# Two of eight experts computed for every row in pieces between routing steps, six gathered and scattered

### What does this kernel compute?

```python
S = jax.nn.sigmoid(xt @ Wg).T              # 8 x 4096
G, I = jax.lax.top_k(S, 1024)              # per expert: gates and row numbers
hid = gelu(xt[I] @ W1 + b1)                # 1024 x 512
out = (hid @ W2 + b2) * G                  # 1024 x 128
new_x = zeros(4096, 128).at[I].add(out)
```

### What was edited?

Experts 6 and 7 are no longer gathered: they are computed for all 4096 rows (8 blocks of 512 rows each), and their gate is set to zero for rows that the expert did not choose (`kept`). Experts 0 to 5 stay as they were, with 48 gathers and 48 scatters. There are thus 28 blocks where there were 16, 16 dense and 12 sparse.

- Their order is `ORDER`. Each block is cut into four pieces: piece 4i is half of the up product of block i, 4i+1 half of the down product of block i-1, 4i+2 and 4i+3 the other halves. One piece stands before the wait for the logits, one behind each of the 13 search steps and one behind the step after them, two before the first one-hot product, and so on; 28 are placed up to the lists' end and 86 follow. Pieces 1 and 3 are empty.
- The dense rows are turned from `rows`. Turns 0 and 1 stand in the last steps of attention; 2 to 5 in pieces 4, 8, 12 and 16; 6 in piece 17 and 7 in piece 20. ScalarE copies each turned block twice (`copy_x1`) and POOL forms its low part (`cut_x1`). The turns of sparse block i stand in piece 4(i-1)+1, and the turned rows are rounded by ScalarE.
- POOL's order becomes: two weight cuts after `normalise_rows(12)`, `cut_x1(0)` and `(1)` before `normalise_rows(15)`, `cut_x1(2)` to `(7)` and two weight cuts behind it, then gather 0, gather 1, and scatter(e), gather(e+2) in turn, then eight additions in the end stage. All of its loops are written out.
- Routing has three groups (expert 0, expert 1, experts 2 to 5), and VectorE multiplies by the row numbers itself.
- The up product has two banks in place of four. Dense sums are kept in `rows`: ScalarE copies expert 6's there (`keep_dense`), VectorE gates them (`gate_first`) and adds expert 7's (`give_dense`). POOL adds `rows` to what is read from `summed`, ahead of the statistics.
- `summed` is read and `out` written with 512 bytes in a run per partition and row tile, where it was 4 KB.
- SP loads six weight tiles of experts 6, 7, 0 and 1 behind group 22's transfers in attention; they were four behind the last group. x of pair 1 is loaded earlier at the start, and some first stack loads are reordered.

The diff, cut to its core ("d" is a dense block, "s" a sparse one):

```diff
-GROUPS = [(0, 2), (2, 6)]
-HOT_TILES = [16, 4]
+SPARSE, DENSE = EXPERTS - 2, (EXPERTS - 2, EXPERTS - 1)
+GROUPS = [(0, 1), (1, 1), (2, 4)]
+HOT_TILES = [16, 16, 8]
...
+ORDER = ([("d", 6, c) for c in range(6)] + [("s", 0, 0), ("s", 0, 1), ("d", 6, 6), ("s", 1, 0), ("s", 1, 1),
+         ("d", 6, 7), ("d", 7, 0), ("d", 7, 1), ("s", 2, 0), ("s", 2, 1), ("d", 7, 2), ("s", 3, 0), ("s", 3, 1),
+         ("d", 7, 3), ("d", 7, 4), ("s", 4, 0), ("s", 4, 1), ("d", 7, 5), ("s", 5, 0), ("s", 5, 1), ("d", 7, 6), ("d", 7, 7)])
+AT = {block: i for i, block in enumerate(ORDER)}
+SPARSE_BLOCKS = [block for block in ORDER if block[0] == "s"]
...
+    at = {(c - 1, 0): ("d", DENSE[0], c) for c in range(2, 6)}
+    at[(4, 1)], at[(5, 0)] = ("d", DENSE[0], 6), ("d", DENSE[0], 7)
+    for block in SPARSE_BLOCKS:
+        at[(AT[block] - 1, 1)] = block
+    return at
...
+TURN_STEP = {(BATCHES - 1) * HEADS + 36: 0, (BATCHES - 1) * HEADS + 39: 1}
...
+        ps_up, ps_turn = banks[:, 0:2], banks[:, 2]
+        ps_down = (banks[:, 4], banks[:, 7])
...
+        summed_rows = summed.rearrange("(t p) d -> p t d", p=P)
+        out_rows = out.rearrange("b s d -> (b s) d").rearrange("(t p) d -> p t d", p=P)
...
+                if g == 22:
+                    for e in DENSE:
+                        load_w1(e)
+                        load_w2(e)
...
+                    for e in range(2):
+                        load_w2(e)
...
+            for e in range(2):
+                sp.wait_ge(w1_cut, e + 1)
+                load_w1(e)
...
+            def cut_x1(c):
+                at = slice(512 * c, 512 * (c + 1))
+                pool.wait_ge(x1_full_made, c + 1)
+                g.tensor_tensor(x1T_lo[:, at], x1_full[:, c % 2], x1T_hi[:, at].bitcast(F32), ALU.subtract
+                                ).then_inc(x1_lo_made, 1)
...
+            normalise_rows(BATCHES - 4)
+            for i, e in enumerate(DENSE):
+                cut_w1(i + 1, e)
+            normalise_rows(BATCHES - 3)
+            normalise_rows(BATCHES - 2)
+            for c in range(2):
+                cut_x1(c)
+            normalise_rows(BATCHES - 1)
+            for c in range(2, QUADS):
+                cut_x1(c)
+                if c in (3, 5):
+                    cut_w1(2 + c // 2, c // 2 - 1)
...
+            pool.wait_ge(rows_stored, 32 * BATCHES)
+            gather(0)
+            gather(1)
+            for e in range(SPARSE):
+                scatter(e)
+                if e + 2 < SPARSE:
+                    gather(e + 2)
+            pool.wait_ge(dense_done, QUADS)
+            for q in range(4):
+                pool.wait_ge(f_in[q], 16)
+                for half in range(2):
+                    at = slice(QT * q + 4 * half, QT * q + 4 * half + 4)
+                    g.tensor_tensor(xc_all[:, at], xc_all[:, at], rows[:, at, 0:D], ALU.add).then_inc(f_added, 1)
...
+            def copy_x1(c):
+                act.wait_ge(turned, c + 1)
+                if c > 1:
+                    act.wait_ge(x1_lo_made, c - 1)
+                s.copy(x1T_hi[:, 512 * c:512 * (c + 1)], ps_turn)
+                s.copy(x1_full[:, c % 2], ps_turn).then_inc(x1_full_made, 1)
...
+            ROUND_AT = {0: 0, 2: 1, 4: 2, 5: 3, AT[("s", 1, 1)]: 4, AT[("d", 7, 0)]: 5}
+            for i in range(len(ORDER)):
+                for half in range(2):
+                    if half == 0:
+                        gelu(i, 0)
+                        gelu(i, 1)
+                        for part in range(2):
+                            if (i, part) in TURNS_AT:
+                                copy_turned(TURNS_AT[(i, part)])
+                    else:
+                        gelu(i, 2)
+                        gelu(i, 3)
+                if i in ROUND_AT:
+                    round_w1(ROUND_AT[i])
+                if i and ORDER[i - 1][0:2] == ("d", DENSE[0]):
+                    keep_dense(i - 1)
...
+            def turn(block):
+                kind, e, c = block
+                number = TURN_NUMBER[block]
+                if kind == "d":
+                    pe.wait_ge(rows_made, 4 * c + 4)
+                    if c:
+                        pe.wait_ge(x1_full_made, c)
+                    else:
+                        pe.wait_ge(first_free, STEPS)
+                    for a in range(4):
+                        mm = t_.transpose(ps_turn[:, a * P:(a + 1) * P], rows[:, 4 * c + a, 0:D], ident)
+                else:
+                    pe.wait_ge(taken_in[2 * (e % 2) + c], 64 * (e // 2 + 1))
+                    if number == QUADS:
+                        pe.wait_ge(x1_full_made, QUADS)
+                    else:
+                        pe.wait_ge(taken_copied, number - QUADS)
+                    for a in range(4):
+                        mm = t_.transpose(ps_turn[:, a * P:(a + 1) * P], taken[:, e % 2, 4 * c + a, 0:D], ident)
+                mm.then_inc(turned, 1)
...
+            def up(i, fs):
+                kind, e, c = ORDER[i]
+                if fs[0] == 0:
+                    if e in DENSE:
+                        pe.wait_ge(w1_cut, DENSE.index(e) + 1)
+                    elif e < 2:
+                        pe.wait_ge(w1_cut, e + 3)
+                    else:
+                        pe.wait_ge(w1_cut_too, e - 1)
+                    if kind == "d":
+                        pe.wait_ge(x1_lo_made, c + 1)
+                    else:
+                        pe.wait_ge(taken_copied, SPARSE_BLOCKS.index(ORDER[i]) + 1)
+                at = slice(512 * c, 512 * (c + 1))
+                hi, lo_ = (x1T_hi[:, at], x1T_lo[:, at]) if kind == "d" else (taken_hi[c][:], taken_lo[c][:])
+                for f in fs:
+                    if FBLK * i + f >= 2:
+                        pe.wait_ge(gelu_done, FBLK * i + f - 1)
+                    cols = slice(f * P, (f + 1) * P)
+                    t_.matmul(ps_up[:, f % 2], w1_hi[e][:, cols], hi, start=True, stop=False)
+                    t_.matmul(ps_up[:, f % 2], w1_hi[e][:, cols], lo_, start=False, stop=False)
+                    t_.matmul(ps_up[:, f % 2], w1_lo[e][:, cols], hi, start=False, stop=True).then_inc(up_full, 1)
+            def down(i, cs):
+                kind, e, c = ORDER[i]
+                if cs[0] == 0:
+                    pe.wait_ge(w2_in[e % 2 + (0 if e < SPARSE else 2)], 16 * (e // 2 + 1 if e < SPARSE else 1))
+                    pe.wait_ge(gelu_done, FBLK * i + FBLK)
+                    if i > 1:
+                        free_down(pe, i - 2)
+                for c4 in cs:
+                    for f in range(FBLK):
+                        mm = t_.matmul(ps_down[i % 2][:, c4 * P:(c4 + 1) * P], hT[:, i % 2, f, c4 * P:(c4 + 1) * P],
+                                       w2_at[e][:, f], start=(f == 0), stop=(f == FBLK - 1))
+                if cs[1] == 3:
+                    mm.then_inc(down_full, 1)
...
+            def piece(number):
+                i, part = divmod(number, 4)
+                if i == len(ORDER):
+                    if part in (0, 1):
+                        down(i - 1, (2 * part, 2 * part + 1))
+                    return
+                if part % 2 == 0:
+                    up(i, (part, part + 1))
+                elif i:
+                    down(i - 1, (part - 1, part))
+                if part < 2 and (i, part) in TURNS_AT:
+                    turn(TURNS_AT[(i, part)])
...
+            pieces(1)
...
+                t_.matmul(ps_a[:, 0:3], same_eb[:], counts[:], start=True, stop=True).then_inc(totalled, 1)
+                pieces(1)
             pe.wait_ge(vector_step, stepped.next())
             t_.matmul(ps_a[:, 0:2 * EXPERTS], ones[:], lo_hi[:].rearrange("p a e -> p (a e)"), start=True,
                       stop=True).then_inc(tensor_step, 1)
+            pieces(1)
...
+            pieces(2)
+            for group, after in ((0, 1), (1, 1)):
+                for part in range(HOT_PARTS[group]):
+                    products(group, part)
+                pieces(1)
+                numbers_of(group)
+                pieces(1)
+            for part in range(HOT_PARTS[2]):
+                products(2, part)
+                pieces(2 if part < HOT_PARTS[2] - 1 else 1)
+            numbers_of(2)
+            pieces(4 * len(ORDER) + 2)
...
+            gate_rows(BATCHES - 2)
...
+                equal(hot_b, slot_b).then_inc(ids_equal, 1)
+                equal(hot_a, slot_a)
+                dve.wait_ge(ids_equal, sum(HOT_PARTS[:group]) + part + 1)
+                these = hot_b[group][:, ts].rearrange("p t e s -> p t (e s)")
+                v.tensor_tensor(these, these, token_id[:, ts].unsqueeze(2).to_broadcast([P, HOT_TILES[group], 32 * n]), ALU.mult
+                                ).then_inc(hot_made, 1)
...
+            def copy_taken(block):
+                kind, e, hb = block
+                count = SPARSE_BLOCKS.index(block) + 1
+                dve.wait_ge(taken_hi_made, count)
```

(40 more changed lines are left out.)

522 lines of the change are left out of this document (217 added, 305 removed).

### What did one profiled run look like?

How to read it: one execution, slowest core, us unless ns; L and a number is a source line. 1 busy time by engine, 2 the same in 40 slices (tenths; PEclk the granted TensorE clock), 3 DMA queues, 4 the chain that set the end, 5 groups by cost and what they waited for, 6 DMA issues and landing times. The chain is left out here.

```text
span 573.6 us, 9967 instructions
## 1 busy us (share of the span) xinstructions
PE 421.4 (73%) x3382; PEld 320.2 (56%) x3383; DVE 318.6 (56%) x877; ACT 263.8 (46%) x551; POOL 289.1 (50%) x379
## 2 busy tenths in 40 slices
PE   5899999999999999999810157999564839392000
PEld 4677776677766676767510134899454829381000
DVE  4577676867667676787369796344222404221025
ACT  3176776767777677677700044543212304040007
POOL 9350436333243534311330057788878888777720
PEclk9999999999999999999955555899868878697555
DMA  3322123332313232230401002244525434243353
GB/s 88 74 63 74 48 59 104 86 85 67 86 52 73 67 89 63 74 78 21 114 19 37 1 6 49 57 83 76 74 48 79 65 61 57 48 38 27 32 160 147
DMA packets 44247, 37.72 MB, mean 66 GB/s; under 512 B 6216, under 2 KB 37992, under 8 KB 44200
## 3 DMA queue, kind: packets, MB, share of 16 engines
q1 hardware_dynamic: 32488, 28.18, 18.2%
q0 software_dynamic: 11264, 8.66, 11.9%
q10 hardware_dynamic: 448, 0.28, 0.2%
HBM read 13.57 MB, written 10.62 MB: 42 GB/s over the span
## 5 line engine op out<-in xcount | busy, mean ns | idle before, releaser
L1201 DVE TENSOR_REDUCE row_max<-banks 128x2 f32<-128x512 f32 x256 | 167.6, 680 | 53.9 <-PE banks L973 52.8
L780 ACT ACTIVATE probs<-banks 128x512 f32<-128x512 f32 x256 | 140.5, 596 | 45.2 <-PE banks L993 42.7
L973 PE MATMUL banks<-k_pad,q_stack 96*128 96x256 f32 x512 | 121.5, 322 | 1.9 <-DMA k_pad<-k_lo 1.9
L672 POOL DMA_INDIRECT summed<-v_flat,to_index x64 | 101.1, 1580 | 23.9 <-issue 20.6
L993 PE MATMUL banks<-q_stack,k_pad 100*128 100x256 f32 (+3 forms) x512 | 102.5, 283 | 0.0
L973 PEld LDWEIGHTS banks<-k_pad,q_stack 96*128 96x128 f32 x512 | 82.1, 197 | 20.4 <-issue 17.2
L825 ACT ACTIVATE hT_flat<-banks,b_cols 128x512 f32<-128x512 f32 x64 | 42.6, 688 | 108.3 <-PE banks L1115 107.3
L1010 PE MATMUL banks<-probs,v_flat 128*32 128x256 f32 x1024 | 81.6, 391 | 0.9
L993 PEld LDWEIGHTS banks<-q_stack,k_pad 100*128 100x128 f32 (+3 forms) x512 | 79.1, 190 | 1.6 <-issue 0.8
L658 POOL DMA_INDIRECT v_flat<-x_table,from_index x64 | 64.0, 1000 | 24.5 <-issue 23.9
L596 POOL TENSOR_SCALAR inverse<-neg_lg 128x16 f32<-128x16 f32 x16 | 4.3, 269 | 123.3 <-ACT neg_lg L772 120.4
(11 more groups left out here) (204 smaller groups left out, 609.5 us busy)
## 6 DMA issues: line engine op xcount, KB each, us to landing
q_stack<-q_hi SPq DMA_DIRECT2D x32, 128.0 KB, 3.1
w_buf<-in_L_ffn_W SPq DMA_DIRECT2D x16, 256.0 KB, 3.2
k_pad<-k_hi SPq DMA_DIRECT2D x60, 64.0 KB
x_table<-rows SPq DMA_DIRECT2D x16, 136.0 KB, 2.4
rows<-in_L_attn_x SPq DMA_DIRECT2D x8, 256.0 KB, 2.9
q_stack<-q_lo SPq DMA_DIRECT2D x16, 128.0 KB, 3.3
summed<-rows SPq DMA_DIRECT2D x16, 128.0 KB, 2.8
hT_flat<-summed SPq DMA_DIRECT2D x4, 512.0 KB, 5.4
```

What stands on the lines that cost most here:

```text
L672: g.indirect_dma_start(summed, bass.IndirectOffsetOnAxis(ap=to_index[:, side, c:c + 1], axis=0), y_out[:, side, c], None, compute_op=ALU.a ...
L780: s.activation(probs[:, h % 8], ps_second[:, h % 2], ACT.Exp, scale=SCALE).then_inc(exp_done, 1)
L973: mm = t_.matmul(ps_first[:, h % 3, i * SEQ:(i + 1) * SEQ], q_stack[0:ROWS_1, n % 2, side, t, i * P:(i + 1) * P], k_pad[0:ROWS_1, n % 2, c ...
L1201: v.tensor_reduce(row_max[:, c, 2 * t:2 * t + 2], ps_first[:, h % 3].rearrange("p (i j) -> p i j", i=2), AX, ALU.max).then_inc(first_free, 1)
```

### How long did it take before?

| | |
|---|---|
| median of 3 runs | 573.29 us |
| the profiled execution | 575.32 us, of which span 573.6 us |
| PE busy | 421.4 us (73%), mean granted clock 0.853 |
| DVE / ACT busy | 318.6 / 263.8 us |
| POOL busy | 289.1 us (50%) |
| L672, scatters | 64, 101.1 us busy, 1580 ns each |
| L658, gathers | 64, 64.0 us busy, 1000 ns each |

### Did it help?

Run time went down by 3.2%.

The changed kernel takes **554.55 us** (median of 4 runs, 554.41 to 556.5), the kernel before, measured beside it, 573.35 us (572.45 to 573.95): ratio 0.968, 95% interval 0.9659 to 0.9701, faster by 18.8 us. The forecast was 544.4 us in a range of 530 to 557. The sign and the range hold; the time is 10.1 us above the forecast. The profiled execution took 556.5 us with a span of 554.9, so its own time is 2.0 above the median, as in the kernel before. Its mean granted clock was 0.928, that of the other three executions 0.938.

A forecast was written before the change was run, and what follows sets the result against it. POOL bounded the expert stage; with 50.1 us of its calls removed, TensorE would end slightly later, at 520.3. Adding 22.7 and 1.7 gave 544.7, or 546.4 with 1.7 around the span; against the median 544.4 us, range 530 to 557.

The forecast's parts named there:

- The logits: Before the search: ScalarE's copies and POOL's first two cuts delay `normalise_rows(15)`, +2.6 us, bounds 0 and 4.
- The new wait of the first scatter: Expert stage: POOL, done with 16 gathers by 375, waits until 384.3 for block 6's result, 9.5 us.
- Search, "+3.2 us": Pieces between search steps at half clock cost 0.7, 1.6 and about 1 us, then the clock rises; bounds 1 and 12.6.
- the rule of collisions: POOL shares SBUF interfaces with VectorE and contends with instructions reading two SBUF inputs; statistics, reading one, meet none.
- Lists, "I add 2.5 us": Routing lists: three POOL cuts fall among VectorE's one-hot tiles, 2.5 us (bounds 0 and 3 x 1.3); first gather at 352.
- The end, "+1.7": End stage: first addition 1.26 us, second 0.4, reads unchanged at 4.0; later additions keep about level with VectorE.
- The bound of +3: End stage: upper bound on the added time if POOL's additions lead VectorE, +3 us.
- "TensorE is a little later": Expert stage: TensorE's 137 us end at 520.3, POOL's last scatter lands at about 519.9.
- Weight loads in attention, "I take 0": Six weight loads ahead of group 23's transfer of maxima cost 0, bounds 0 and 3 us.
- B: Rival, chance 0.18: clock at half through the search and after short gaps, 12.6 instead of 3.2 us; 554, up to 560.
- A: Rival, chance 0.2: POOL still sets the end, running from 374.8 for 130.4 us, reads 13.5 us earlier; 531 us.
- C: Rival, chance 0.04: TensorE at 1.2 GHz over the expert stage, 242 us of pieces, 105 more; about 658 us.

The follow-up runs named there:

- Run 1: The changed kernel with `cut_x1(6)` and `cut_x1(7)` moved from before gather 0 to between gather 0 and gather 1: 543.42 us, ratio 0.9463.
- run 2: The changed kernel without most of POOL's cuts (8 columns subtracted where it had 512): 546.4 us, ratio 0.9536.
- run 5: The changed kernel with the 13 pieces between the search steps standing in one run behind the last step: 569.0 us, ratio 0.991.
- run 9: The kernel of run 8 with a piece moved between the two products of the lists of experts 0 and 1: 539.29 us, ratio 0.9411.
- run 8: The changed kernel with the edits of run 1, run 3 and run 6, and first weight cuts of experts 0 and 1 behind gather 0: 542.53 us.
- run 4: The kernel before, with only `summed` and `out` in the changed layout of 512-byte runs: 573.85 us, ratio 0.9997.
- run 3: The changed kernel with ScalarE alone scaling the first quarter in the end stage, VectorE none: 551.82 us, ratio 0.9619.
- run 7: The changed kernel without the third matmul of every up quarter of expert 7's eight blocks: 553.64 us, ratio 0.9639.
- run 6: The changed kernel with four matmuls of unused results in each of the empty pieces 1 and 3: 550.74 us, ratio 0.9613.
- run 10: The kernel of run 9 with the first weight cuts of experts 0 and 1 back between the cuts of the search: 537.88 us, ratio 0.9378.

### Why was the prediction right in kind and 10 us off in size?

**What held.** Of 128 indirect calls 96 are left, 32 are gone, and POOL was what the expert stage waited for. The logits moved by 2.8 (forecast 2.6). `cut_x1(7)` held gather 0, as read from POOL's written order. The new wait of the first scatter was 9.2 us (9.5), TensorE's idle time at block 6 8.8, the way from first gather to first scatter 32.0 (32.3), and the last down product ended at 522.7, within a microsecond of the last scatter's start. The forecast had expert 0's list ready at 341 and gather 0 8.4 us later for the order alone; in the trace the list was written by 346.7 and the gather began 10.6 us later. Run 1 shows that the place of the two cuts costs 11.1 us in all: foreseen, and priced near it.

**What failed, by its step.**
- *Search, "+3.2 us"*: it was 5.55. The first half-clock steps came as priced (0.7 and 1.6); piece 5, priced at about 1, cost 0.1, as the clock had risen. Missing was the collision of POOL's cuts with VectorE's smallest operations: +0.2, +1.4, and in this execution +1.4 more when the clock fell behind it. The prediction had the rule of collisions and used it only for one-hot tiles; run 2 shows it in the search, run 5 that without pieces and cuts no step is longer than 2.04 us.
- *Lists, "I add 2.5 us", first gather at 352*: it was 357.3, of which some 2.5 us are the logits and the search and 2.8 the lists. The collisions' own time was near the term: 3.2 us on VectorE's tiles. Nothing was put down for the clock: TensorE idled 3.38 us for a tile, the down piece behind took 3.78 us instead of 2.0, and `cut_x1(7)` depends on it. The gap is there without the collisions, shorter, and the half clock with it (run 2). Run 2 takes 4.3 us out of this stretch; run 9 takes 1.8 out of run 8's by putting a piece into the gap.
- *The end, "+1.7"*: it was 5.4. Reads cost next to nothing more, as said, but the stores in short rows 0.7 at the end, for which it had no term (run 4). The first addition came with 1.4 us (1.3 foreseen), the second with 0.7 (0.4), 0.2 of it statistics that were slower beside the additions. The sentence that the additions keep level with VectorE compared sums and forgot that two kinds of VectorE's operations cannot run beside them: 2.6 us, of which run 3 gives 2.2 back. Statistics were hardly held: 1.85 us for eight tiles, where they took 1.61. The bound of +3 was too low for this.
- *"TensorE is a little later" than POOL*: the length from the first scatter to the reads was right within 1.5 us, but who sets it was not, and so the nearness is in part luck. From the end of block 6's down product TensorE took 135.4 us (387.3 to 522.7) where 137 were forecast, and the reads came 4.1 us behind it, when the last scatter had landed. POOL alone needs 136.7 us from the first scatter to the reads (run 7), where the forecast's undisturbed count of calls gave 131.9 (130.4 less the last call's 1.87, and 3.4 from its start to the reads). Of the 4.8 us between, about 2.1 are the wait of the last expert's scatters for the landing of those before, for which the count had no term, and the rest are longer calls. Taking 7.4 us from TensorE gives back 0.9. No run takes a call from POOL here, so that POOL alone would give the time back was not tried.
- *Weight loads in attention, "I take 0"*: one stall of 0.91 us near 121, within the bounds of 0 and 3; it was not tried apart.

**The rivals.** The time is B's 554, its cause is not. B had half clock through the whole search and 12.6 us lost there. Half clock lengthened three of the twelve steps by over half a microsecond, 3.7 us in all, and the kernel with a warm clock is 3.8 us faster (run 6). The Trainium skill's passage in TensorE: Matmul & The Clock Gate (A second HAM failure mode), that short idling between groups can send the clock back and forth, is borne out in a small way: in the search a gap of 1.78 us was followed by a piece at half clock, while like gaps in runs 3, 6, 7 and 10 were not; in the lists a gap of 1.25 us was (run 2). A's mechanism, POOL as what sets the end, holds behind the first scatter, though by less than two microseconds (run 7), and the version of run 10 comes within 7 us of A's 531 once the first gather stands at 341.6 instead of 357.3. C did not occur: from 385 to 512 the granted clock was 1.00. Its price of 658 is 105 us on top of B's 554; on the forecast's own sum it would be 649.

What stays open: why the clock fell behind the collision in the traces of the changed kernel and of run 1 and not in four others with the same gap, and with it how much of run 6's 3.8 us the eight matmuls earn in an ordinary execution.

### What carries over to other kernels?

When work is used as filling between the steps of another engine's chain, read the written order of every queue it passes: an operation needed late that stands ahead of one needed first costs its whole lateness (11.1 us for two cuts of 1.3). Price an engine's helper operations also by what they block: two POOL subtractions of 1.28 us cost a search step 1.4 us though the blocked operations are 0.22 us long, and the gap so opened cost as much again in clock in one execution. Where TensorE's load begins with holes, matmuls of no use in them can be the cheapest change of all (3.8 us here).

### What did the runs show of the hardware?

- A VectorE operation with two inputs, or a plain scaling, that meets a POOL subtraction or addition ends only with POOL's or behind it: 0.22 us became 0.75, 0.97 and 1.12, 0.17 became 0.76, 0.60 became 2.58 (for two tiles). The tile of the earlier trace rows was a case of it. The threshold comparison between the two cuts (0.15 us) ran on, and the statistics nearly (1.85 us for eight where they took 1.61). The Trainium skill (SBUF — State Buffer, SBUF: two separate sides) calls the shared ports an exclusive lock for the whole instruction; the rows agree, and POOL pays as well (cuts of 1.45, 1.71 and 2.13 us beside tiles, 1.28 alone).
- The collision's price is set by who waits next, not by the length of what collides: in the search both operations lie on the chain, at the end one of them does for 2.2 us.
- Eight matmuls whose results nobody uses made the kernel 3.8 us faster (1.9 to 3.45 of them seen in the search); one piece moved into a gap of the lists made it 3.2 us faster (1.1 of them seen in a part that the edit doesn't touch).
- Shortening the awaited work left POOL's total nearly as it was (133.4 against 134.1 us): without the 1.7 us for which POOL was held by a result, the calls took 1.0 us longer in return, an expert's sixteen 25.3 to 26.2 us. Undisturbed calls, 1.25 and 1.87 us apart, are no safe price for a long run of them.
